# Rows of maxima stacked under the queries, one matmul for the keys, small operations on GpSimd, another order of the round

## The edit

The rows of maxima are put into rows 96 to 127 of `stack`, beneath the 96 rows of the queries, and the constant that selects a head's row into the same rows beneath the keys. One matmul over 128 rows then gives the key product with the maxima subtracted. The transposed maxima now land on partitions 96 to 127, are cast there as before, and a second copy on VectorE spreads them over the four heads of the step. The four small operations that split the maxima go from VectorE to GpSimd. `ticks` has another order, in which a part of a unit's last steps lies in the next round, and GpSimd now follows it too.

```diff
--- before.py
+++ after.py
@@ -295,7 +295,6 @@
         wproj_next, wfc2_next = carve(2, D), carve(2, D)
         vecs = carve(8)
         bias = carve(8)
-        msel = carve(HG, P, dt=BF16)
         L1W, L1B, L2W, L2B, PB, F2B, F1B = 0, 1, 2, 3, 4, 5, 6
         QB, KB, VB, HB, OB, FB = 0, 1, 2, 3, 5, 6
         Q_TERMS = (0, 0, 0, 1, 1, 2)
@@ -311,7 +310,7 @@
                    "p_hi p_mid p_lo t_projected t_added t_squared t_vared t_logged t_rstd "
                    "t_normed t_fc1 t_gelu t_fc2 t_done").split():
             sem(n_)
-        for n_ in "a_scores a_max a_hi a_res a_mid a_lo a_mT a_mrows a_keys a_exp a_pv a_sums a_logsum a_rsum a_out".split():
+        for n_ in "a_scores a_max a_hi a_res a_mid a_lo a_mT a_mcopied a_mrows a_keys a_exp a_pv a_sums a_logsum a_rsum a_out".split():
             sem(n_)
         STEPS = 4
         PER = {"a_scores": 16, "a_max": 16, "a_keys": 16, "a_exp": 16}
@@ -339,78 +338,83 @@
 
 
             if tail:
-                yield "keys", -1, 3, 0
+                yield "mrow", -1, 3, 0
+                yield "values", -1, 2, 0
             if cur:
-                yield "mrow", 0, 0, 0
+                yield "scores", 0, 0, 1
             if prep:
                 yield "p_var", 1, 0, 0
+            if tail:
+                yield "keys", -1, 3, 0
+            if sq:
+                yield "p_sq", 2, 0, 0
+            if cur:
+                yield "max", 0, 0, 0
             if old:
                 yield "t_fc2", -2, 0, 0
             if cur:
+                yield "mrow", 0, 0, 0
                 yield "scores", 0, 1, 0
             if tail:
                 yield "norm", -1, 2, 0
-                yield "keys", -1, 3, 1
             if prep:
                 yield "p_qk", 1, 0, 0
             if cur:
                 yield "scores", 0, 1, 1
-                yield "max", 0, 1, 0
             if prep:
                 yield "p_res", 1, 0, 0
+            if fold:
+                yield "fold", 0, 0, 0
+            if tail:
+                yield "keys", -1, 3, 1
             if cur:
+                yield "max", 0, 1, 0
+                yield "scores", 0, 2, 0
                 yield "keys", 0, 0, 0
-            if sq:
-                yield "p_sq", 2, 0, 0
             if tail:
                 yield "values", -1, 3, 0
-            if fold:
-                yield "fold", 0, 0, 0
             if cur:
+                yield "keys", 0, 0, 1
                 yield "mrow", 0, 1, 0
-                yield "keys", 0, 0, 1
-                yield "scores", 0, 2, 0
+            if prep:
+                yield "p_split", 1, 0, 0
+            if cur:
+                yield "max", 0, 2, 0
             if tail:
                 yield "norm", -1, 3, 0
             if cur:
+                yield "scores", 0, 2, 1
                 yield "keys", 0, 1, 0
-                yield "scores", 0, 2, 1
-                yield "max", 0, 2, 0
             if tail:
                 yield "t_proj", -1, 0, 0
+            if cur:
+                yield "keys", 0, 1, 1
+                yield "values", 0, 0, 0
+            if tail:
                 yield "t_sq", -1, 0, 0
             if cur:
-                yield "scores", 0, 3, 0
-                yield "keys", 0, 1, 1
                 yield "mrow", 0, 2, 0
-                yield "values", 0, 0, 0
-                yield "norm", 0, 0, 0
-                yield "scores", 0, 3, 1
-                yield "keys", 0, 2, 0
             if prep:
                 yield "p_v", 1, 0, 0
+            if cur:
+                yield "norm", 0, 0, 0
+                yield "keys", 0, 2, 0
             if tail:
                 yield "t_var", -1, 0, 0
             if cur:
-                yield "max", 0, 3, 0
+                yield "scores", 0, 3, 0
+                yield "values", 0, 1, 0
             if tail:
                 yield "t_rstd", -1, 0, 0
             if cur:
+                yield "max", 0, 3, 0
                 yield "keys", 0, 2, 1
-                yield "values", 0, 1, 0
-            if prep:
-                yield "scores", 1, 0, 0
-            if cur:
+                yield "scores", 0, 3, 1
                 yield "norm", 0, 1, 0
-                yield "mrow", 0, 3, 0
             if tail:
                 yield "t_fc1", -1, 0, 0
             if prep:
-                yield "scores", 1, 0, 1
-            if cur:
-                yield "values", 0, 2, 0
-            if prep:
-                yield "max", 1, 0, 0
+                yield "scores", 1, 0, 0
 
         def layers(eng, prefetch, fold_prep, fold_tail, rnd, chain_only, run=lambda u, steps: None):
 
@@ -424,7 +428,7 @@
             fold_prep(0, None)
             fold_tail(0, None)
             chain_only(first)
-            run(first, (("p_sq", 1, 0, 0), ("scores", 0, 0, 0), ("scores", 0, 0, 1), ("max", 0, 0, 0)))
+            run(first, (("p_sq", 1, 0, 0), ("scores", 0, 0, 0)))
             rnd(first, prep=True, tail=False, old=False, sq=True)
             rnd(second, prep=True, tail=True, old=False, sq=True)
             with eng.Fori(0, DEPTH - 1) as L:
@@ -518,15 +522,17 @@
 
             @block.gpsimd
             def _(pool):
-                credit(pool, "p_mid p_lo")
+                credit(pool, "p_mid p_lo a_hi a_res a_mid a_lo")
                 pool.memset(vaug, 1.0).then_inc(s_ones, 1)
-                pool.memset(msel, 0.0).then_inc(s_sel, 1)
-                pool.wait_ge(s_sel, 1)
+                pool.wait_ge(s_ones, 1)
+                pool.memset(stack[KROWS:P].rearrange("p a h s n -> p (a h s n)"), 0.0).then_inc(s_sel, 1)
                 for part in range(3):
-                    pool.affine_select(out=msel, in_=msel, compare_op=ALU.not_equal, fill=1.0,
-                                       base=-HG * part, pattern=[[-1, HG], [0, P]],
-                                       channel_multiplier=1).then_inc(s_sel, 1)
-                    pool.wait_ge(s_sel, part + 2)
+                    for b in range(2):
+                        for g in range(2):
+                            pool.wait_ge(s_sel, 4 * part + 2 * b + g + 1)
+                            sel = stack[KROWS:P, b, HG * g:HG * g + HG, 1]
+                            pool.affine_select(out=sel, in_=sel, compare_op=ALU.not_equal, fill=1.0, base=-HG * part,
+                                               pattern=[[-1, HG], [0, T2]], channel_multiplier=1).then_inc(s_sel, 1)
 
                 def split(u):
 
@@ -538,18 +544,42 @@
                     passed(pool)
                     pool.tensor_tensor(parts[:, :, 2], res32, parts[:, :, 1], ALU.subtract).then_inc(sems["p_lo"], 1)
 
+                def maxima(u, i):
+                    ap = i % 2
+                    mp = mparts[:, ap]
+                    done(pool, "a_max", u, 2 * (2 * i + 1) + 1)
+                    passed(pool)
+                    done(pool, "a_mT", u, i - 2)
+                    passed(pool)
+                    pool.tensor_scalar(mp[:, :, 0:HG], negmax[:, ap], 1.0, 0.0, ALU.mult, ALU.add).then_inc(sems["a_hi"], 1)
+                    done(pool, "a_hi", u, i)
+                    passed(pool)
+                    pool.tensor_tensor(negres[:, ap], negmax[:, ap], mp[:, :, 0:HG], ALU.subtract).then_inc(sems["a_res"], 1)
+                    done(pool, "a_res", u, i)
+                    passed(pool)
+                    pool.tensor_scalar(mp[:, :, HG:2 * HG], negres[:, ap], 1.0, 0.0, ALU.mult, ALU.add).then_inc(sems["a_mid"], 1)
+                    done(pool, "a_mid", u, i)
+                    passed(pool)
+                    pool.tensor_tensor(mp[:, :, 2 * HG:3 * HG], negres[:, ap], mp[:, :, HG:2 * HG], ALU.subtract).then_inc(sems["a_lo"], 1)
+
+                def run(u, steps):
+                    for name, d, i, t in steps:
+                        if name == "max":
+                            maxima(shift(u, d), i)
+                        elif name == "p_split":
+                            split(shift(u, d))
+
                 def rnd(u, prep, tail, old, cur=True, fold=None, sq=False):
-                    if prep:
-                        split(shift(u, 1))
+                    run(u, ticks(prep, tail, old, cur, fold is not None, sq))
 
                 nothing = lambda L, u: None
-                layers(pool, lambda L: None, nothing, nothing, rnd, split)
+                layers(pool, lambda L: None, nothing, nothing, rnd, split, run)
 
             @block.tensor
             def _(pe):
                 credit(pe, "p_vared p_qk_mm p_v_mm t_projected t_vared t_fc1 t_fc2 "
                            "a_scores a_mT a_keys a_pv")
-                pe.wait_ge(s_sel, 4)
+                pe.wait_ge(s_sel, 13)
                 pe.wait_ge(s_ones, 1)
                 pe.wait_ge(s_zero, 5)
 
@@ -644,9 +674,9 @@
                                 last.then_inc(sems["a_scores"], 1)
                     elif name == "mrow":
                         done(pe, "a_lo", u, i)
-                        done(pe, "a_mrows", u, i - 1)
```

(31 more changed lines are left out.)

## The computation

```python
h = jnp.concatenate([cls, tok], axis=1) + pos_embed          # (64, 197, 128) f32
for i in range(DEPTH):                                       # 4 layers, 8 heads of 16
    y = layernorm(h, ln1_w[i], ln1_b[i])
    q, k, v = ...  # y @ qkv_w[i] + qkv_b[i], by heads
    attn = jax.nn.softmax(jnp.einsum('bhnd,bhmd->bhnm', q, k) * scale, axis=-1)
    o = jnp.einsum('bhnm,bhmd->bhnd', attn, v)
    h = h + (o.transpose(0, 2, 1, 3).reshape(B, NTOK, DIM) @ proj_w[i] + proj_b[i])
    y = layernorm(h, ln2_w[i], ln2_b[i])
    h = h + (gelu(y @ fc1_w[i] + fc1_b[i]) @ fc2_w[i] + fc2_b[i])
```

## Where the time went without the edit

| what | value |
|---|---|
| time, median of 3 (lowest to highest) | 5409.01 us (5408.01 to 5409.48) |
| the profiled execution: its time, its span | 5402.89 us, 5401.1 us |
| TensorE (PE) busy in the span | 4734.3 us, 88% |
| VectorE (DVE) | 4210.1 us, 78% |
| ScalarE (ACT) | 3728.4 us, 69% |
| GpSimd (POOL) | 1800.1 us, 33% |
| second matmul of the keys (L661), 4096 | 801.6 us busy, 250 ns one |

### Profiler output for the unedited kernel

How to read it: one execution, slowest core, us unless ns; L and a number is a source line. 1 busy time by engine, 2 the same in 40 slices (tenths; PEclk the granted TensorE clock), 3 DMA queues, 4 the chain that set the end, 5 groups by cost and what they waited for, 6 DMA issues and landing times. The chain is left out here.

```text
span 5401.1 us, 106946 instructions
## 1 busy us (share of the span) xinstructions
PE 4734.3 (88%) x29773; PEld 2747.0 (51%) x29773; DVE 4210.1 (78%) x9915; ACT 3728.4 (69%) x6817; POOL 1800.1 (33%) x1049
## 2 busy tenths in 40 slices
PE   7988999989999989999899999587888788878876
PEld 2325666666666666666666665233333333333332
DVE  2017888878888778888788887299999999999997
ACT  4546777767777767777677777577676767667764
POOL 0001111101111011111111110377777777877775
PEclk9989999999999999999999999699999999999999
DMA  9974444424444334444244443277777777777775
GB/s 108 111 76 60 54 54 53 54 51 54 54 54 53 54 52 54 54 54 54 50 55 54 54 54 42 79 259 257 258 263 258 263 252 258 264 257 258 262 258 217
DMA packets 355956, 692.06 MB, mean 128 GB/s; under 512 B 44407, under 2 KB 290080, under 8 KB 355712
## 3 DMA queue, kind: packets, MB, share of 16 engines
q1 hardware_dynamic: 355712, 689.37, 54.2%
HBM read 523.03 MB, written 11.26 MB: 99 GB/s over the span
## 5 line engine op out<-in xcount | busy, mean ns | idle before, releaser
L1176 POOL TENSOR_TENSOR arena<-arena 128x916 f32<-128x916 f32 x512 | 1089.6, 2144 | 448.8 <-DMA arena<-rows_bc 386.9
L1505 DVE TENSOR_TENSOR_SCAN ps<-ps,arena 128x458 f32<-128x458 f32 x1024 | 1080.9, 1100 | 73.4 <-POOL arena L1176 57.1
L851 DVE TENSOR_REDUCE arena<-ps 128x2 f32<-128x394 f32 (+1 forms) x2048 | 1056.8, 556 | 60.0 <-PE ps L640 52.5
L746 ACT ACTIVATE arena<-ps 128x394 f32<-128x394 f32 (+1 forms) x2048 | 899.6, 491 | 117.4 <-PE ps L661 104.7
L1427 ACT ACTIVATE ps<-arena 128x456 f32<-128x456 f32 x1024 | 645.9, 643 | 477.3 <-DVE ps L1505 476.0
L536 POOL TENSOR_SCALAR arena<-arena 128x788 bf16<-128x788 f32 x128 | 108.5, 847 | 2601.1 <-DVE arena L826 2601.1
L659 PE MATMUL ps<-arena 96*128 96x197 bf16 (+1 forms) x4096 | 806.0, 252 | 46.0 <-DVE arena L866 35.7
L661 PE MATMUL ps<-arena 128*128 128x197 bf16 (+1 forms) x4096 | 801.6, 250 | 0.0
L1303 PE MATMUL ps<-arena,ident 128*128 128x458 f32 x1024 | 537.2, 608 | 249.1 <-DVE arena L1513 247.8
L1513 DVE TENSOR_TENSOR arena<-ps,arena 128x458 f32<-128x458 f32 x1024 | 589.9, 617 | 0.0
L640 PE MATMUL ps<-arena 96*128 96x197 bf16 (+1 forms) x4096 | 537.7, 252 | 7.7 <-DMA arena<-arena 5.9
(11 more groups left out here) (228 smaller groups left out, 7748.4 us busy)
## 6 DMA issues: line engine op xcount, KB each, us to landing
arena<-rows_bc SPq DMA_DIRECT2D x512, 916.0 KB, 4.7
arena<-arena SPq DMA_DIRECT2D x1536, 98.5 KB, 4.2
arena<-in_x SPq DMA_DIRECT2D x192, 196.0 KB, 18.9
out<-arena SPq DMA_DIRECT2D x32, 128.0 KB
rows_bc<-arena SPq DMA_DIRECT2D x64, 57.2 KB
out<-arena SPq DMA_DIRECT2D x32, 101.0 KB
arena<-in_txt SPq DMA_DIRECT2D x32, 32.0 KB, 4.1
arena<-in_L_tok_qkv_w SPq DMA_DIRECT2D x4, 192.0 KB
```

Source lines behind the costliest of these rows:

```text
L746: sc.activation(probs[0:KT[t], ap, t, 2 * j:2 * j + 2].rearrange("p b n -> p (b n)"), ps[0:KT[t], 2 + j, 0:2 * NT], ACT.Exp).then_inc(sems ...
L851: dve.tensor_reduce(negmax[0:KT[t], ap, t, 2 * j:2 * j + 2], ps[0:KT[t], j, 0:2 * NT].rearrange("p (b n) -> p b n", b=2), AX.X, ALU.max, n ...
L1176: pool.tensor_tensor(flat(inp[:, n % DEEP]), flat(du[:, par]), bcrep[:, n % RING, 0], ALU.mult).then_inc(sems["m_inp"], 1)
L1505: dve.tensor_tensor_scan(ps[:, 2 + k, 0:S2], ps[:, k, 0:S2], inp[:, n % DEEP, k], 0.0, ALU.mult, ALU.add).then_inc(sems["m_scan"], 1)
```

## Expected

TensorE was taken to lead at 21.7 busy us a round, then TensorE and VectorE at about 19; 19.4 plus idle was taken as 21.7 us, saving 1.85 us in 128 rounds, some 237 us: 5170 us, range 5080 to 5300.

## On the chip

The edit cost 3.5% of the run time.

The changed kernel takes 5602.26 us (median of 4 runs, 5589.6 to 5606.53), the kernel before 5409.24 us on the same chip: ratio 1.0349, 95% interval 1.033 to 1.0369. It is slower by 193 us, though 4096 matmuls are gone.

What follows compares the result with a forecast made beforehand.

Steps and rivals of the forecast that it cites:

- TensorE sets the pace, and 2.8 us less of it a round shorten the round: In the layers' rounds: 32 matmuls fewer at 0.09 us each cut TensorE's busy time from 21.7 to 18.9 us a round.
- Idle time as a small allowance: In each round: TensorE idled 1.8 us before; 2.6 to 2.8 us of idle against the longer bound gives 21.7 us.
- The copy's price, 0.55 to 0.96 us: Four VectorE broadcast copies a round, 788 bf16 elements each: up to 0.96 us per copy, about 0.55 at twice the rate.
- GpSimd has room: GpSimd, busy 106 of 1000 us, can take the maxima's small operations, though their chain should last longer than 0.8 us.
- Nothing changes outside the layers: Outside the 128 rounds, setup included: no change in time; the whole saving of some 237 us comes from the rounds.
- The round of 23.5 us: Length of a round before the change: 170 L856 operations in the stretch, four a round, give 42.5 rounds of 23.5 us.
- VectorE falls to 17.8 us a round at best: VectorE's 18.3 us a round lose 2.7 us of small operations, gain four copies, and become 17.8 to 19.4 us.
- The way to the other side, 1.2 us of waiting in each of four steps: Slower case: GpSimd's four operations and the slow copy expose waits, VectorE's 19.4 us grow to 24.3, 5510 us; chance of slower 0.09.

## Review

### Why the prediction was wrong

The main cause of the measured 193 us: the matmuls that were taken out bought little, because TensorE did not set the pace of a round, while the broadcast copy that came with the single matmul is held once a round by an operation of GpSimd for about 1.3 us, with TensorE idle behind it. That operation is the subtraction with which GpSimd splits the next unit's queries and keys into bf16 parts. With the copy reading PSUM, and GpSimd's program unchanged, the kernel took 5467.2 us instead of 5602.3. With the split delayed by one wait, so that the copy met no subtraction, it took 5500.8 us, 84 over the kernel before instead of 193. With the second matmul of the keys simply left out of the kernel before, the time rose from 5416.6 to 5519.6 us.

Where the 193 us lie, by the traces: the 512 copies took 348.4 us, and 512 of 0.366 us would be 187.4, so 161 us were spent being held. In 28 of 121 regular rounds (under 26 us, without a layer's start) the round was also longer by some 1.6 us (about 25.1 against a mean of 23.5 in the other 93), 45 us in all; in each of the 28 the granted clock fell to half for a while. The first round began 27 us later, about 23 of them behind GpSimd's filling of the stack. That makes 233, so everything else together saved about 40 us, where 237 were forecast. These shares are read from durations. The two runs without held copies won back 135 and 109 of the 206 us of held copies and halved clock, and each had a new cost of its own: a longer copy in the one, longer waits for GpSimd's small operations in the other.

- **TensorE sets the pace, and 2.8 us less of it a round shorten the round (the step that failed).** The busy share of 92% was read as the limit. Without the second matmul and with all else as before, the round fell from 22.5 to 22.1 us where the clock stayed up, a seventh of the 2.8 us; in most rounds the clock then fell to half, and the mean round was 0.9 us longer. TensorE's waits for VectorE's four small operations on the maxima rose from 36.0 to 74.0 us in 1000: the matmuls had mostly filled waits. The stacked rows with the single matmul alone, in the old order and with the small operations on VectorE, showed the same, larger: 5796.9 us, with these waits at 89.1 us. The 2.8 us were too large as well: by the busy time of two rounds at full or nearly full clock, TensorE's share fell by 2.0 us (from 21.28 to 19.26).
- **Idle time as a small allowance.** The forecast took 2.6 to 2.8 us of idle time in a round of 21.7 us; added to the longer bound, VectorE's 19.4 us, it would have given 22.0 to 22.2 us. Measured were 4.1 us of idle time in a round of 23.5 us at full clock. It also forgot that TensorE's idle time can have a second price: in the changed kernel an idle stretch of 1.89 us was followed by 2.82 us for four matmuls that take 1.56 us in the next round, as the granted clock had fallen from 2.4 to 1.2 GHz. The Trainium skill, in "TensorE: Matmul & The Clock Gate", section "What's actually happening", has the array's clock follow how busy it has been recently. That fall agrees; but an idle stretch of 1.77 us one round later was followed by full clock, so the single wait does not decide it.
- **The copy's price, 0.55 to 0.96 us.** Alone it was 0.366 us, better than forecast, and from PSUM 0.986 us, near the upper bound. The miss was that its price depends on GpSimd: beside the subtraction it took 1.6 to 1.9 us in 120 of 121 cases. The Trainium skill, in "SBUF — State Buffer", section "SBUF: two separate sides", says of the ports that VectorE and GpSimd share: "The shared pair is an **exclusive lock**, not a bandwidth split". The trace agrees twice: all 121 held copies ended 0.23 us after GpSimd's subtraction of 1.68 us, and at the start four copies of weights that took 0.80 us before took 9.33 us beside a GpSimd memset of 10.60 us.
- **"GpSimd has room".** True of its time (236 us busy in 1000), and its chain of four is longer than on VectorE, as foreseen (1.36 us from 1503.60 to 1504.96, against 0.8). Room in time was not the question; what it holds while it works was.
- **Nothing changes outside the layers.** Wrong by about 23 us at the start, where GpSimd now clears and fills the selecting rows of the whole stack.
- **The round of 23.5 us.** It came from counting operations in 1000 us that held the start of a layer. Regular rounds were 22.53 us, so the idle time to be won was smaller from the outset.
- **VectorE falls to 17.8 us a round at best.** That held: 17.8 us with the split delayed, 19.2 us in the changed kernel with the held copy.
- **The way to the other side, 1.2 us of waiting in each of four steps.** The direction was right, the mechanism not: one wait of 1.3 us in one step, and it was GpSimd's split, not its chain of small operations. With that chain back on VectorE, and the split placed late in both kernels, the time rose by 101 us.

What stays open: 58 us remain in the kernel with the copy from PSUM (5467.2 against 5409.3). Some 23 of them are the filling of the stack; for the rest its copy of 0.99 us, where the kernel before has a cast of 0.35, is the likely cause, which was not tried by itself: TensorE waits for it 52.8 us in 1000, where it waited 11.7 for the cast. Nor is it known why the clock falls in most rounds of the kernel before when its second matmul is left out, and stays at 0.97 in the kernel with the copy from PSUM, which has as few matmuls in another order.

### What to carry to other kernels

A busy share of 92% did not make TensorE the limit of this software pipeline: leave the work out in a trial kernel and see whether the round shortens, before building something to replace it. Before a copy from SBUF to SBUF goes on VectorE in a loop, look at what GpSimd does at that time, and read a copy whose mean is far from its median as a wait in disguise; a slower form of the copy, from PSUM, may be the faster kernel. Work that fills TensorE's waits may keep its clock up: without the second matmul and with nothing else changed, the granted clock went from 0.97 to 0.92 and the kernel took 1.9% longer.

### What the runs showed of the hardware that was not expected

The hold is inside the instruction's duration: the line of the changed kernel's broadcast copy shows 362/366/1889 ns (least, median, longest) and hardly any idle time before it, and VectorE counts as busy meanwhile. The copy that reads PSUM was not held at all, 983 to 993 ns in 512 of 512 with GpSimd's subtraction beside 124 of them.

Not every VectorE operation from SBUF to SBUF is held, and the kernel before already had some that were. In the kernel before, at the start of a layer, beside GpSimd's subtraction (L539):

```profile
1175.69 1.68 POOL L539 TENSOR_TENSOR arena<-arena 128x788 bf16<-128x788 f32 x1 [0.18 <-POOL arena L536]
1175.90 0.40 DVE L800 TENSOR_REDUCE arena<-arena 128x2 f32<-128x256 f32 x1
...
1176.53 0.87 DVE L803 TENSOR_SCALAR arena<-arena 128x5 f32<-128x5 f32 x1
```

The reduction takes 0.40 us, as it does alone in the kernel after (0.41). The small TENSOR_SCALAR, 0.17 us alone there, lasts until the subtraction is done.

Taking 4096 short matmuls out of a kernel, and nothing else, made it slower by 1.9%, and the granted clock in the layers, 1000 to 2000 us, went from 0.97 to 0.92. The clock fell there without a long pause of TensorE. Its matmuls ahead of a fall, in the kernel without the second matmul:

```profile
1519.76 0.51 PE L640 MATMUL ps<-arena 96*128 96x197 bf16 x4
1520.96 0.51 PE L659 MATMUL ps<-arena 96*128 96x197 bf16 x4 [0.69 <-DVE arena L865]
1521.43 0.84 PE L640 MATMUL ps<-arena 96*69 96x197 bf16 x4
1522.26 2.82 PE L609 MATMUL ps<-arena 128*128 128x394 f32 x4
```

The longest idle time in these rows is 0.69 us, and the four matmuls L609 still ran mostly at half clock: they take 2.82 us, where four of this shape take 1.56 us at full clock in the changed kernel.
